# Stage three of a graph-attention and expert kernel: another order of the pair loop, and earlier connection weights

**Profile.** The page is one execution under the profiler, slowest core; times in us unless marked ns, Lnnn a source line. Parts: engine busy times, 40 slices in busy tenths (PEclk is TensorE's granted clock), DMA queues, the critical chain, the costliest instruction groups (busy, mean ns, idle before and its releaser), DMA issues. The chain is left out here.

```text
span 3113.3 us, 50118 instructions
## 1 busy us (share of the span) xinstructions
PE 2863.2 (92%) x17738; PEld 2650.7 (85%) x17739; DVE 2186.5 (70%) x5871; ACT 1343.6 (43%) x2797; POOL 812.9 (26%) x1298
## 2 busy tenths in 40 slices
PE   8999997999999999999998598998898898899897
PEld 8999997999999999999997477777777777777776
DVE  5877753666666666666664678777777777777774
ACT  2332222333233233233232466566566556556653
POOL 1570173110110110110110233333343333333331
PEclk9999998999999999999999699999999999999998
DMA  4543345332332332332322344544454454454441
GB/s 178 190 149 130 130 129 181 110 115 98 116 115 99 114 118 97 113 117 99 114 102 83 112 120 114 138 130 109 128 144 110 124 142 115 116 137 130 110 110 36
DMA packets 150451, 375.10 MB, mean 120 GB/s; under 512 B 34869, under 2 KB 34885, under 8 KB 150190
## 3 DMA queue, kind: packets, MB, share of 16 engines
q1 hardware_dynamic: 87822, 246.67, 22.3%
q0 software_dynamic: 62368, 125.09, 16.7%
HBM read 268.79 MB, written 104.45 MB: 120 GB/s over the span
## 5 line engine op out<-in xcount | busy, mean ns | idle before, releaser
L1911 ACT ACTIVATE hT_hi<-banks 128x512 fp32r<-128x512 f32 x316 | 171.9, 595 | 638.4 <-PE banks L831 638.3
L1564 DVE SCALAR_TENSOR_TENSOR mixed<-banks,small_f,mixed 128x256 f32<-128x256 f32 x632 | 261.8, 478 | 246.6 <-PE banks L822 246.6
L672 PE MATMUL banks<-w_hi,hT_lo 128*128 128x344 f32 x1264 | 328.1, 320 | 0.0
L672 PE MATMUL banks<-w_lo,hT_hi 128*128 128x344 f32 x1264 | 327.0, 320 | 0.0
L672 PE MATMUL banks<-w_hi,hT_hi 128*128 128x344 f32 x1264 | 327.0, 320 | 0.0
L1895 ACT ACTIVATE T<-HG,small_f 128x256 f32<-128x256 f32 x632 | 265.4, 497 | 123.5 <-DVE small_f L1534 119.7
L574 POOL DMA_INDIRECT HG<-table,slot_meta x158 | 157.8, 999 | 448.2 <-DVE mixed L1556 401.7
L568 POOL DMA_INDIRECT G<-table,slot_meta x80 | 82.6, 1032 | 691.8 <-DVE GS_lo L1518 578.5
L672 PE MATMUL bank<-wfc_hi,hT_hi 128*128 128x512 f32 x632 | 256.2, 405 | 2.7 <-DVE hT_lo L1572 2.0
L1572 DVE SCALAR_TENSOR_TENSOR hT_lo<-banks,hT_hi 128x512 fp32r<-128x512 f32 x316 | 202.1, 681 | 71.1 <-ACT hT_hi L1911 71.0
L672 PE MATMUL bank<-wfc_hi,hT_lo 128*128 128x512 f32 x632 | 248.6, 393 | 0.0
(11 more groups left out here) (271 smaller groups left out, 7626.5 us busy)
## 6 DMA issues: line engine op xcount, KB each, us to landing
HG<-table SPq DMA_DIRECT2D x78, 1032.0 KB
table<-rowa SPq DMA_DIRECT2D x79, 516.0 KB, 3.0
table<-rowb SPq DMA_DIRECT2D x79, 516.0 KB, 3.4
x<-bfc_bc POOLq DMA_DIRECT2D x79, 256.0 KB, 3.6
x<-fb_twice POOLq DMA_DIRECT2D x79, 256.0 KB, 6.3
xa<-in_x SPq DMA_DIRECT2D x39, 512.0 KB, 5.1
x<-in_x SPq DMA_DIRECT2D x78, 256.0 KB, 3.5
out<-outb SPq DMA_DIRECT2D x78, 256.0 KB, 2.1
```

What stands on the lines that cost most here:

```text
L672: ins = pe.matmul(o, l[:, k, :], r[:, k, a:z], start=(k == 0 and i == 0), stop=(k == last and i == 2), skip_group_check=True)
L1564: v.scalar_tensor_tensor(mixed[u][:, cols], bank[banks + h // 2][:, (h % 2) * C:(h % 2 + 1) * C], m.rden[:, u, h:h + 1], mixed[u][:, cols] ...
L1911: act.activation(hT[u][0][:, 4 * half:4 * half + 4, :].rearrange("p k n -> p (k n)"), bank[3 + half], ACT.Relu).then_inc(relu_hi, 1)
```

**Starting point.**

| what | value |
| --- | --- |
| median of 3 runs | 3118.13 us (3115.32 to 3118.83) |
| profiled execution, its own time | 3115.05 us |
| its span | 3113.3 us |
| PE busy | 2863.2 us (92%) |
| DVE busy | 2186.5 us (70%) |
| ACT busy | 1343.6 us (43%) |
| POOL busy | 812.9 us (26%) |
| from 2000 to 2200 us: PE, DVE, ACT busy | 180.23, 157.29, 122.15 us |
| from 1700 to 1736 us: PE busy | 0.00 us |

**Task.**

```python
def reference(x, src, dst, gnn weights, ffn weights):        # x: 10000 x 512, 10000 edges + 10000 self loops
    h = relu(gat_conv(layernorm(x), W1, a_src1, a_dst1, b1)) # 4 heads of 256, softmax over the edges into a node
    h = relu(gat_conv(h, W2, a_src2, a_dst2, b2))
    x = x + h @ Wfc + bfc                                    # Wfc: 1024 x 512, the "connection weights"
    y = layernorm(x)
    top_p = normalised top 2 of softmax(y @ Wg)              # 8 experts
    for i in range(2):                                       # all experts run on the input, scaled by top_p[i]
        x = x + sum over experts of (gelu((y * top_p[i]) @ W1e + b1e) @ W2e) + b2_sum
    return x
```

**Change tried.**

- In the loop of stage three the edge work of the next pair (`turn_masked`, `maximum`, `shifts`, `edge_logits`, `weigh_own`, `weigh`, `scale_high`) comes at the head of the iteration on PE, DVE and ACT. The second tile's `gelu_high`, `gelu_low`, `feed_out` and `finish` move into the iteration after.
- `gate` is split: its maximum is taken (`gate_top`) some instructions before the rest. On ACT `gate_gelu` is split into `gate_tanh` and `gelu`; from `scale_high` to the end of an iteration there is no Exp any more, so the order of functions is Exp, Exp, Tanh, Gelu, Tanh, Gelu, where it was Exp, Tanh, Gelu, Exp, Tanh, Gelu.
- Residual rows are loaded to buffers of their own (`xin`) and get their bias there, a pair ahead. `finish` writes its sum over x2, and the store reads it there.
- The connection weights are loaded from DRAM at the start of stage two. The expert weights, loaded then before, are loaded at the start of stage three, and their high and low parts are made in the first iteration. The rows of the table that pairs 0 and 1 of stage three need by position are loaded before the last stores of stage two.

```diff
@@ -166,9 +166,10 @@
 
 
         only_b = Space(nc, agg.end)
-        f1_raw = only_b.take("f1_raw", [P, KD, 2, FG])
-        f2_raw = only_b.take("f2_raw", [P, KF, D])
-        wfc_raw = Space(nc, only_b.end).take("wfc_raw", [P, KH, D])
+        wfc_raw = only_b.take("wfc_raw", [P, KH, D])
+        feed_raw = Space(nc, only_b.end)
+        f1_raw = feed_raw.take("f1_raw", [P, KD, 2, FG])
+        f2_raw = feed_raw.take("f2_raw", [P, KF, D])
         biases = only_b.end
         b1_bc = only_b.take("b1_bc", [P, HC])
         b2_bc = only_b.take("b2_bc", [P, ROW])
@@ -178,7 +179,7 @@
 
         only_c = Space(nc, agg.end)
         x2 = [only_c.take(f"x2_{b}", [P, 2, D]) for b in range(2)]
-        outb = [only_c.take(f"outb{u}", [P, D]) for u in range(2)]
+        xin = [only_c.take(f"xin{u}", [P, D]) for u in range(2)]
         xn2 = only_c.take("xn2", [P, 2, D])
         xT2 = [only_c.pair(f"xT2_{u}", [P, KD, P]) for u in range(2)]
...
@@ -447,6 +448,36 @@
                         sp.wait_ge(stored[u], 16 * (PAIRS - u))
 
                 wait_table(stored1)
+                sp.dma_start(wfc_raw[:, :, :], wfc.rearrange("(k p) n -> p k n", p=P)).then_inc(wfc_in, 16)
+                for q in range(PAIRS):
+                    s, m = pair_of(q, 0), pair_of(q + 2, 0)
+                    if m:
+                        load_h(m, table1)
+                    if q == PAIRS - 1:
+                        for early_pair in range(2):
+                            sp.wait_ge(blended, 4 * (TILES - 1 + early_pair))
+                            for u in range(2):
+                                sp.wait_ge(stored2[u], 32)
+                            load_h(pair_of(early_pair, 1), table2, freed=True)
+                    for u in s.us:
+                        t = s.t(u)
+                        sp.wait_ge(h2_done, 3 * t + 3)
+                        sp.dma_start(table2[t * P:(t + 1) * P, :], rowb[u][:, :]).then_inc(stored2[u], 16)
+
+                def x_load(s, u):
+                    lo, n = x_rows(s.q, u)
+                    wait(sp, x2_done, s.t(u) - 1)
+                    sp.dma_start(xin[u][0:n, :], x[lo:lo + n, :]).then_inc(xc_in[u], 16)
+
+                def out_store(s, u):
+                    lo, n = x_rows(s.q, u)
+                    sp.wait_ge(out_sum, s.t(u) + 1)
+                    sp.dma_start(out[lo:lo + n, :], x2[s.b][0:n, u, :]).then_inc(out_stored[s.b][u], 16)
+
+                wait_table(stored2)
+                sp.wait_ge(wc_lo_done, 1)
+                for u in range(2):
+                    x_load(pair_of(0, 1), u)
                 for e in range(EX):
                     sp.dma_start(f1_raw[:, :, e // EH, (e % EH) * DFF:(e % EH + 1) * DFF],
                                  f1[e].rearrange("(k p) f -> p k f", p=P)).then_inc(f_raw_in, 16)
@@ -455,46 +486,19 @@
                                  wg[:, j * EH:(j + 1) * EH].rearrange("(k p) e -> p k e", p=P)).then_inc(f_raw_in, 16)
                 sp.dma_start(f2_raw[:, :, :],
                              f2.rearrange("e f d -> (e f) d").rearrange("(k p) d -> p k d", p=P)).then_inc(f_raw_in, 16)
-
...
-                for q in range(PAIRS + 1):
-                    m, p = pair_of(q + 2, 1), pair_of(q - 1, 1)
+                for q in range(PAIRS + 2):
+                    o, n, m = pair_of(q - 2, 1), pair_of(q + 1, 1), pair_of(q + 2, 1)
+                    if o:
+                        for u in o.us:
+                            out_store(o, u)
                     if m:
                         load_h(m, table2)
-                    if p:
-                        n = pair_of(q + 1, 1)
-                        for u in p.us:
-                            out_store(p, u)
-                            if n and u in n.us:
-                                x_load(n, u)
-                for u in range(2):
-                    sp.wait_ge(out_stored[u], 16 * (PAIRS - u))
+                    if n:
+                        for u in n.us:
+                            x_load(n, u)
+                for b in range(2):
+                    for u in range(2):
+                        sp.wait_ge(out_stored[b][u], 16 * (PAIRS // 2 - b * u))
...
                     pool.tensor_scalar(shift, mean, y, -1.0, ALU.mult, ALU.mult).then_inc(c_root, 1)
 
                 def bias_x(s, u):
-                    alone(pool, (xc_in[s.b][u], 16 * (s.h + 1)))
-                    pool.dma_start(x2[s.b][:, u, :], bfc_bc[:, :], accum_op=ALU.add).then_inc(x_biased[s.b][u], 16)
+                    alone(pool, (xc_in[u], 16 * (s.q + 1)))
+                    pool.dma_start(xin[u][:, :], bfc_bc[:, :], accum_op=ALU.add).then_inc(x_biased[u], 16)
...
+                        gather(pair_of(q, 0), table1, slot_index(pair_of(q, 0)))
+
+                def fast_c():
+                    for q in range(2):
+                        gather(pair_of(q, 1), table2, slot_index(pair_of(q, 1)))
+                    pool.wait_ge(c_const, 1)
+                    bias_x(pair_of(0, 1), 0)
+                    for q in range(PAIRS + 1):
+                        p, s, n, m = (pair_of(q + i, 1) for i in (-1, 0, 1, 2))
+                        if p and 1 in p.us:
+                            roots(p, 1)
+                        if m:
+                            gather(m, table2, slot_index(m))
+                        if s and 1 in s.us:
+                            bias_x(s, 1)
+                        if p:
+                            for u in p.us:
+                                bias_out(p, u)
+                        if s:
+                            roots(s, 0)
+                        if n:
+                            bias_x(n, 0)
+
...
@@ -1029,50 +1038,55 @@
 
                 def fast_c():
                     prepare(pair_of(0, 1))
-                    pe.wait_ge(wc_hi_done, 3)
-                    pe.wait_ge(wc_lo_done, 3)
-                    pe.wait_ge(c_const, 1)
-                    for q in range(PAIRS + 1):
-                        p, s, n = (pair_of(q + i, 1) for i in (-1, 0, 1))
+                    pe.wait_ge(wc_hi_done, 1)
+                    pe.wait_ge(wc_lo_done, 1)
+                    for q in range(PAIRS + 2):
+                        o, p, s, n = (pair_of(q + i, 1) for i in (-2, -1, 0, 1))
                         two, ptwo = s and 1 in s.us, p and 1 in p.us
                         if s:
                             connect(s, 0, range(0, 4))
+                        if n:
+                            turn_masked(n, 2 * (q - 1))
+                            turn_onehot(n)
+                        if o and 1 in o.us:
+                            feed_out(o, 1, o.t(0) + 2)
                         if two:
                             aggregate(s, 1)
+                        if n:
+                            target_values(n)
+                        if q == 1:
+                            pe.wait_ge(wc_hi_done, 3)
+                            pe.wait_ge(wc_lo_done, 3)
+                            pe.wait_ge(c_const, 1)
                         if p:
                             for u in p.us:
-                                turn_x2(p, u, PAIRS + min(q + 1, PAIRS))
+                                turn_x2(p, u, PAIRS + min(q + 2, PAIRS))
                         if s:
                             connect(s, 0, range(4, KH))
                         if two:
                             turn_mixed(s, 1)
-                        if n:
-                            turn_masked(n, 2 * q)
-                            turn_onehot(n)
                         if p:
                             feed_in(p, 0, p.t(0))
+                        if n:
+                            sum_weights(n)
                         if two:
                             connect(s, 1, range(0, 4))
                         if n:
-                            target_values(n)
+                            aggregate(n, 0)
                         if ptwo:
                             feed_in(p, 1, p.t(0))
-                        if n:
-                            sum_weights(n)
+                        if two:
+                            connect(s, 1, range(4, 6))
                         if p:
                             turn_gelu(p, 0, PAIRS + min(q + 2, PAIRS))
                         if two:
-                            connect(s, 1, range(4, KH))
-                        if n:
-                            aggregate(n, 0)
+                            connect(s, 1, range(6, KH))
+                        if n:
+                            turn_mixed(n, 0)
                         if p:
                             feed_out(p, 0, p.t(0) + len(p.us))
                         if ptwo:
                             turn_gelu(p, 1, PAIRS + min(q + 2, PAIRS))
-                        if n:
-                            turn_mixed(n, 0)
-                        if ptwo:
-                            feed_out(p, 1, p.t(0) + len(p.us))
 
                 with pe.If(total < 1):
...
@@ -1682,18 +1696,23 @@
```

(179 more changed lines are left out.)

**Forecast.** The prediction took the tensor engine to set stage three's pace, with gaps at the entry and in the loop. From 3118 us it took 20 us (22 less 2 given back) and 24 us for the loop: 3074 us, range 3045 to 3100.

**After the run.** Faster: a run takes 1.2% less time than it did.

| | before | after |
| --- | --- | --- |
| median | 3118.32 us (3115.32 to 3118.83, 4 runs) | 3078.98 us (3076.75 to 3080.31, 4 runs) |
| ratio | | 0.9879, 95% interval 0.9867 to 0.9892 |
| span of the profiled execution | 3113.3 us | 3075.1 us |
| PE, DVE, ACT busy | 2863.2, 2186.5, 1343.6 us | 2872.0, 2177.5, 1250.8 us |
| instructions of ACT | 2797 | 2721 |

The kernel is 39 us (1.2%) faster. Every PE matmul is still there (17738 in both). ACT has 76 instructions fewer, two for each of 38 pairs, and these are table loads.

A forecast was written before the change was run, and what follows sets the result against it.

The forecast's parts named there:

- the two main mechanisms: Stage three: earlier conversion of the connection weights at its entry; shorter tensor engine waits in its loop through the new order.
- three terms of the sum: Stage three: 22 us removed at the entry, 2 us given back in the first iteration, 24 us taken for the loop.
- Entry: Start of stage three: connection weights' copy starts right after the last product, first transposes at about 1714 us, removing 22 us.
- Given back in the first iteration: First iteration of stage three: expert weights' loads share DMA engines with the gathers, conversions fall there; may cost 2 us.
- The loop's period: Loop of stage three: 33.3 us a pair, waits from 3.3 to about 2.5 us, 31 us over 39 pairs, taken as 24.
- the hand count: Loop of stage three: following one pair through gave about 2.5 us of waits for 3.3; called rough, so 31 became 24 us.
- fixed floor: Loop of stage three: of 33.3 us a pair the tensor engine waits 3.3 us, so 30.0 us is its floor.
- Halved table loads: ACT in the loop: two loads of 1.28 us a pair in place of four, shortening its way to the last relu.
- The way to the other side: Iteration's end: more vector engine work in a row costs the tensor engine 1 us a pair, 3137 us; slower had chance 0.06.

**Why the prediction was right.**

The prediction said that the kernel would get faster at two places, the entry of stage three and its loop, and named 3074 us with a range of 3045 to 3100 us; measured were 3078.98 us. The direction and the two main mechanisms held; three terms of the sum were off in size, and one was missing. That it came within 5 us is partly luck: the loop and the first iteration came out 13.0 us worse than expected, the entry and the unforeseen tail 7.2 us better.

- **The main cause.** The 39 us are two separate gains. With the entry's part alone (connection weights and position rows loaded before stage three, the expert weights converted in its first iteration) and the old order of the loop the kernel took 3100.42 us, 17.5 us less than the kernel before (12 to 22 us by its interval): the first transposes of stage three no longer wait for the conversion of the weights. The new order of the loop, with buffers of their own for the residual rows, brings the other 21.4 us: PE waits 2.6 us a pair where it waited 3.3 us, and the stretch after the loop is shorter.
- **Entry: 22 us expected, 24.0 us measured.** PE's idle time before the first transposes was 38.11 us, ended by the masks, which stood behind the conversions of the weights, and is 13.20 us, ended by the masks right behind the first gather. The prediction estimated 1714 us for the first transposes, from the issue of the last gather at 1708.67 us; they start at 1712.59 us, but it is the first gather, issued at 1703.32 us, that the masks wait for until 1710.83 us. It named the load of the connection weights and the conversions behind it. With that load alone put back to the start of stage three the kernel took 3088.04 us, 9.1 us more, as the load then landed in 10.8 us where it had taken 18.6 us behind the position rows of two pairs. So the load of these weights was late in part because of the rows queued ahead of it, which the prediction did not name; what bringing those rows forward is worth once the weights come early was not tested.
- **Given back in the first iteration: 2 us expected, 6.6 us measured.** The expert weights are converted there. Their low parts take 4.52 us on DVE, ahead of the sum that releases PSUM bank 5 for the next product, and PE waits 5.57 us for it. All PE's waits between the first transposes and pair 2 grew by 5.0 us. The prediction took the first iteration to have room for nearly all of the conversion. In proportion this term was the most mis-sized; in microseconds it was the loop's.
- **The loop's period: 0.8 us a pair from the hand count, 31 us cut to 24 us; measured 0.36 us a pair steady, 15.6 us in pairs 2 to 38.** The prediction divided 1100 us by 33 counted waits and read 33.3 us a pair; from one residual sum to the same sum of the next pair it is 33.7 us before and 33.35 us after. The waits fell from 3.3 to 2.6 us a pair, close to the 2.5 us expected, and the steady period by half of that. That is the step that failed: the prediction let a saved wait shorten the pair by as much, with 30.0 us of PE work as a fixed floor, and the period less the waits grew from 30.4 to 30.8 us with the same products. The traces show two things there. PE stops four times a pair where it stopped three times (the wait for `gsum`, which the transposes of the gelu sum need, is counted 66 times in the loop and was 33 times). And the products with the connection weights are begun four times a pair with a longer first step (0.31 to 0.34 us to the next start, inside a run 0.23 us), where it was twice; the mean of the first of their three kinds rose from 402 to 415 ns. No run separates the two. Of the 15.6 us, 2.3 us are one long pair of the kernel before (36.05 us beside 33.7 us), in which DVE waited 2.59 us for the bias on the residual rows. The kernel with the entry's part alone has it in the same pair; the kernel after, in which the bias is added a pair ahead, has not.
- **Halved table loads: right, and with two more a pair the gain is gone.** The prediction had two loads of ACT's function tables a pair in place of four; the traces have 76 loads in place of 152. With two a pair put back by a one-column Exp between the first tile's gelu and the second tile's tanh the kernel took 3151.46 us, with a one-column Tanh in the same place, which calls for no load, 3079.21 us. Two loads of 1.28 us cost 1.9 us a pair at that place, and with them the new order is slower than the kernel before. The old order had its loads in other places, so this is not what they cost there. The new order makes this possible: with the edge work ahead of the gates, both Exp of a pair come before the first tanh. The Trainium skill, page "ScalarE: Activation LUTs", section "Table sets: the hidden batching unit", says to batch functions by their set and not by function; the trace agrees, as Tanh after Gelu and Tanh after Exp both run without a load. The same page of the Trainium skill, section "What ACT_TABLE_LOAD costs", has 1283 ns for the load, which the rows (1.28 us) show, and 2.66 us for a switch with a drain; here the load starts 0.02 us after the end of the copy before it, the function follows 1.29 us after the start of the load, and two loads came to 1.9 us a pair, so for this kernel the measurement stands against the longer figure.
- **The way to the other side: right in kind.** A longer row of work on DVE at the end of an iteration was feared, at 1 us of PE's time a pair. It is there: from the low parts of the last relu to those of the second tile's gelu DVE has no gap, and PE waits 0.82 us for it. But a wait for the same low parts was there before, 1.3 us a pair, and the new one is in its place and not on top of it.
- **Missing: the tail.** From the residual sum of pair 38, the last but one, to the end took 77.0 us and takes 71.8 us. The prediction had no term of its own for it. With the entry's part alone this stretch took 76.0 us, so the gain belongs to the new order; 3.1 us of it lie between the sums of pairs 38 and 39 (32.8 and 29.7 us). Which step of the order brings it was not tested.

**What to carry to other kernels.**

Where ACT switches between two table sets, count the loads in an iteration and see whether ACT's stretch between two hand-overs has gaps as long as a load: here ACT was busy for 55% of the loop, and two loads more, 2.6 us, still cost 1.9 us a pair. Weights that a later stage needs can be brought in during the one before, and so can the other loads that would be queued ahead of them; but their conversion, moved into a first iteration, costs again if it stands ahead of what releases the tensor engine. Measure a loop's period from one landmark over many iterations, not from a count of waits in a window.

**What the runs showed that was not expected.**

- The same 2048 KB load landed in 18.6 us behind two loads of 1032 KB, in 10.8 us without these but beside the first gathers, and in 11.2 us at the start of stage two.
- One pair of 40 took 2.3 us longer in the kernel before, and the same pair in the kernel with the entry's part alone. The accumulating load of the bias for its first tile was issued at 2690.70 us, 0.34 us ahead of a load of 1032 KB of position rows, and landed after 8.3 us; in the pair before it was issued 2.35 us ahead of that load and landed after 3.4 us. The sum that needs it started 2.59 us after DVE was free. Biased a pair ahead, as in the kernel after, it does not show. Timeline of the kernel before, 2690 to 2700 us:

```profile
...
2690.70 0.99 POOL L610 DMA_DIRECT2D x<-bfc_bc  x1 [1.93 <-DMA x<-in_x]
...
2691.04 0.46 SPq L400 DMA_DIRECT2D HG<-table  x1
...
2699.12 0.69 DVE L1696 TENSOR_TENSOR x<-bank,x 128x512 f32<-128x512 f32 x1 [2.59 <-DMA x<-bfc_bc]
...
```
